# Another order of the work, and other PSUM banks, where step 0 passes to step 1 of a fused attention and expert kernel

## The chip, the cores and the metric

The kernel runs on one core of one Trainium2 chip. Its time is the device time in microseconds (us), the median of three runs. The core has five engines, each with its own queue, which it works through in order: TensorE (PE in the profile, with its weight loads shown as PEld), VectorE (DVE), ScalarE (ACT), GpSimd (POOL) and SyncE (SP), which issues DMAs. Engines wait for each other by semaphores: an instruction ends with a count, and another engine's queue stands still until that count is reached.

## What is computed

The input is 16 sequences of 128 tokens with 128 features, and a context of the same shape. Two layers follow each other, cut here to what matters:

```python
# layer 0: autocorrelation mixing (FFT, top-k shifts), then a low-rank feed forward with gelu
# layer 1: cross-attention
attn = softmax(Q @ K.T / sqrt(128));  x = x + (attn @ V) @ Wo + bo
# layer 1: routed experts, two iterations
logits = gelu(xf @ w_r1 + b_r1) @ w_r2 + b_r2           # the router
top_p, top_i = top_k(softmax(logits), 2)                # 2 of 8 experts per token
for _ in range(2):
    ctx = concat([integrated, v])
    shared = gelu(ctx @ w_s1 + b_s1) @ w_s2 + b_s2      # parts alpha, beta, gate
    routed = gelu(ctx @ expert_w1[e] + b1) @ expert_w2[e] + b2
    v_next = sigmoid(alpha) * v - softplus(beta) * (x - mu)
    x_next = x + 0.1 * sigmoid(gate) * v_next           # then a refinement of x_next
```

Only tokens' own two experts count, weighted by their probabilities, and a halting network scales the refinement.

## The kernel before

The 2048 tokens are worked on in four chunks of 512 columns (`NCH = 4`, chunks 0 to 3). The attention half runs chunk by chunk. The expert half runs in eight steps `s` (two iterations of four chunks). A step does three things.

- `hidden(s)` on TensorE: five tiles of 128 hidden units (j = 0 to 3 for pairs of experts, and `HT` = 4 for the shared network), three products each, in PSUM banks 6 and 7 or 7 and 6 in turn. ScalarE takes each through a gelu (`hidden_gelus`, L583). That counts up `hid` for an expert tile and `hsu` for the shared one.
- VectorE masks each tile by the experts that a token chose (`kept`, L1031) and splits the result into a high and a low half (`high` and `lower`; counts `hhi` and `hlo`). In steps 1 to 3 (`MOVED`) the low halves of tiles 2 and 3 are made by DMAs instead.
- `controls(s, part)` on TensorE (L1708) multiplies the halves with the second weights, for the parts BETA, GATE and, in the second iteration, ALPHA. It works through six tiles i = 1 to 6. Two masks per j make i = 1, 2 of j = 1, i = 3, 4 of j = 2, i = 5, 6 of j = 3. Each tile is a `high(i)` of two matmuls and a `low(i)` of one. Tile j = 0 and the shared network stand in `row_tiles` and `shared`. The sum lies in three banks, 3 to 5 or 0 to 2 in turn, and ScalarE reads it (`squashed`). The argument `between` names functions that stand ahead of a given i. "BETA 0" below is `controls(0, BETA)`.

Everything is written out by hand: each engine's order is the order of its code. The attention of chunk 3 and the routing of chunks 2 and 3 are not done when the steps begin. Their small steps stand in the `between` tables of BETA 0, GATE 0 and BETA 1:

- `ln_tok` transposes a chunk (count `tok_ps`), `ln_stats` on VectorE takes its mean and variance (`lve`), GpSimd raises it to the power -0.5 (L477, count `lrs`), `ln_spread` on TensorE spreads it over the partitions, `center` subtracts the mean (ScalarE's `center_evac`, count `cx`), and `ln_scale` on VectorE multiplies (count `zn`).
- `router1`, its gelu, `router2` and `logits` (count `lg`) make the router's result, and `route` on VectorE picks two experts.
- `expand(c)` spreads the chosen experts' numbers over the partitions and `expand_evac` copies them (count `idx`). `expand_weights(c)` and `weights_evac` (count `cb`) do so with their weights, which GpSimd's `weigh` makes after ScalarE's `second_exp`. `slot_masks` and `state_split` on VectorE prepare the inputs of `hidden`.

`busy` issues matmuls without a use, ahead of a wait.

## Time and profile before

| what | before |
|---|---|
| median of three runs | 336.68 us (336.48 to 337.09) |
| the profiled execution's own time | 337.09 us |
| its span, first to last instruction | 335.3 us |
| TensorE busy | 315.3 us, 94% of the span |
| VectorE busy | 264.6 us, 79% |
| ScalarE busy | 194.7 us, 58% |
| GpSimd busy | 45.7 us, 14% |
| chain of work that ended last | PE 75%, DVE 15%, ACT 5% |
| mean granted TensorE clock | 0.990 |

The expert steps begin near 118 us. BETA 0, GATE 0, BETA 1 and GATE 1, which the change touches, fill 118 to 168 us. A timeline row gives the start in us, the duration in us, the engine, the line, what is written from what, how many instructions are merged, and in brackets the idle time ahead of it with the instruction that ended it. The duration of a matmul is modelled and overlaps the next; the distance between two starts is what counts.

### The profile page before, as it was taken

What the parts mean: (1) busy time and instruction counts of PE and PEld (TensorE: products, weight loads), DVE (VectorE), ACT (ScalarE), POOL (GpSimd) and SP (SyncE); (2) the same over time, 40 slices, a digit from 0 to 9 for tenths busy, and PEclk for the clock granted to TensorE, in tenths of its full rate; (3) what the DMA queues carried; (4) which work ended last, traced back from release to release, by engine and by line L of the source; (5) the groups of instructions that cost most, each with busy time, mean ns of one, the idle gap of its engine ahead of it and who ended that gap; (6) DMA issues with size and microseconds to landing.
All of it is one profiled execution on the core that took longest, in us unless ns stands there. A gap on an engine that the chain in (4) does not pass through costs nothing.

```text
span 335.3 us, 4378 instructions
## 1 busy us (share of the span) xinstructions
PE 315.3 (94%) x1482; PEld 222.4 (66%) x1490; DVE 264.6 (79%) x541; ACT 194.7 (58%) x307; POOL 45.7 (14%) x55
## 2 busy tenths in 40 slices
PE   4989999989999989986989999999999999998995
PEld 4764598555466557664757767777767777766763
DVE  1472847676668997979999889999987996999693
ACT  3410123545869657688887867648367546635733
POOL 0030012112111610239710121001001000000000
PEclk9978999999999999999999999999999999999999
DMA  7999970000000000063170651001001000000001
GB/s 259 428 421 313 269 289 0 0 3 1 0 0 2 0 3 0 0 194 60 63 180 11 188 95 33 0 0 33 0 1 33 1 0 28 5 0 31 2 0 63
DMA packets 13173, 25.21 MB, mean 75 GB/s; under 512 B 608, under 2 KB 9056, under 8 KB 11872
## 3 DMA queue, kind: packets, MB, share of 16 engines
q1 hardware_dynamic: 11712, 20.75, 17.2%
q0 software_dynamic: 1440, 4.19, 6.8%
q8 instruction: 12, 0.20, 0.2%
q14 instruction: 9, 0.07, 0.1%
HBM read 16.55 MB, written 1.05 MB: 52 GB/s over the span
## 4 chain that ended last, share of the span: by engine, by line
PE 75%; DVE 15%; ACT 5%; issue 3%; DMA 1%; DVEq 0%; ACTq 0%
PE ps L1379 71%; PE ps L1479 1%; DVE ring L1041 1%; DVE hm_even L1060 1%; DMA pA<-in_packA 1%; DVE st L828 1%; ACT ring L555 1%; PE ps L1596 1%; ACT L555 1%; DVE a L844 1%; PE ps L1500 1%; PE ps L1466 1%; DVE hm_even L1053 1%; ACT hB L547 1%; DVE ctxT L1270 1%
## 5 line engine op out<-in xcount | busy, mean ns | idle before, releaser
L1379 PE MATMUL ps<-hm_even,ew_hi 128*128 128x512 f32 (+1 forms) x152 | 49.7, 421 | 1.9 <-ACT xi L533 1.2
L1379 PE MATMUL ps<-hm_odd,ew_hi 128*128 128x512 f32 (+1 forms) x148 | 47.6, 421 | 0.0
L1379 PEld LDWEIGHTS ps<-hm_even,ew_hi 128*128 128x128 f32 (+1 forms) x152 | 26.3, 188 | 8.5 <-issue 2.4
L1379 PEld LDWEIGHTS ps<-hm_odd,ew_hi 128*128 128x128 f32 (+1 forms) x148 | 25.7, 189 | 5.5 <-issue 0.5
L607 ACT ACTIVATE hid<-ps,pB 128x512 f32<-128x512 f32 x32 | 21.8, 688 | 11.0 <-PE ps L1379 10.3
L477 POOL TENSOR_TENSOR zz<-zz,mhalf 128x4 f32<-128x4 f32 x12 | 14.8, 1236 | 95.8 <-DVE zz L933 95.8
L1379 PE MATMUL ps<-hm_even,ew_lo 128*128 128x512 f32 (+1 forms) x72 | 25.3, 392 | 0.0
L1379 PE MATMUL ps<-x_hi,w1x_hi 128*128 128x512 f32 x40 | 18.6, 466 | 3.9 <-ACT hid L607 2.0
L1379 PE MATMUL ps<-hm_odd,ew_lo 128*128 128x512 f32 (+1 forms) x64 | 22.3, 394 | 0.0
L1041 DVE SCALAR_TENSOR_TENSOR ring<-ring,pB,hid 128x1024 f32<-128x1024 bf16 x16 | 20.5, 1282 | 0.6
L1379 PE MATMUL ps<-zz,pB 128*128 128x512 f32 (+3 forms) x52 | 19.5, 504 | 0.5 <-DVE zz L1314 0.5
L547 ACT ACTIVATE hB<-ps 128x512 f32<-128x512 f32 x16 | 9.3, 596 | 16.9 <-PE ps L1379 16.9
L1379 PE MATMUL ps<-ring,a 128*128 128x512 f32 x32 | 17.4, 698 | 1.0 <-DVE a L844 1.0
L1379 PE MATMUL ps<-x_lo,w1x_hi 128*128 128x512 f32 x40 | 15.9, 397 | 0.0
L1379 PE MATMUL ps<-x_hi,w1x_lo 128*128 128x512 f32 x40 | 15.8, 394 | 0.0
L1379 PE MATMUL ps<-zz,wz 128*128 128x512 f32 x32 | 15.4, 601 | 0.3 <-ACT hB L547 0.3
L658 ACT ACTIVATE kv<-ps 128x1024 f32<-128x1024 f32 x15 | 15.3, 1020 | 0.0
L1379 PEld LDWEIGHTS ps<-b,ring 128*128 128x128 f32 x128 | 14.7, 192 | 0.6 <-issue 0.5
L1379 PE MATMUL ps<-b,ring 128*128 128x128 f32 x128 | 15.0, 276 | 0.0
L1379 PE MATMUL ps<-hB,wz 128*128 128x512 f32 x32 | 14.9, 594 | 0.0
L1379 PEld LDWEIGHTS ps<-hm_even,ew_lo 128*128 128x128 f32 (+1 forms) x72 | 12.4, 188 | 2.2
L1379 PEld LDWEIGHTS ps<-zz,pB 128*128 128x128 f32 (+2 forms) x52 | 8.9, 182 | 7.2 <-issue 5.4
(323 smaller groups left out, 758.6 us busy)
## 6 DMA issues: line engine op xcount, KB each, us to landing
ring<-in_fc1b SPq DMA_DIRECT2D x4, 1024.0 KB, 17.9
ring<-in_fc2a SPq DMA_DIRECT2D x4, 1024.0 KB, 7.1
hm_odd<-hm_odd SPq DMA_DIRECT2D x4, 512.0 KB, 2.9
packC<-in_packC SPq DMA_DIRECT2D x1, 1152.0 KB, 9.1
pB<-in_packB SPq DMA_DIRECT2D x1, 1077.0 KB, 8.3
ctxT<-in_ctxT SPq DMA_DIRECT2D x2, 512.0 KB, 6.3
xtok<-in_xtok SPq DMA_DIRECT2D x1, 1024.0 KB, 8.9
xT<-in_xT SPq DMA_DIRECT2D x1, 1024.0 KB, 10.9
```

Of the source, the lines that this page charges most:

```text
L477: pool.tensor_tensor(lrs[:, n, :], lve[:, n, :], mhalf[:, 0:BPC], ALU.pow)\
L547: act.activation(hB[:, c % 2, f, :], bank[2 + f % 2][:, :], ACT.Gelu_apprx_tanh)\
L555: act.activation(prob[:, c % 2, j, :], prob[:, c % 2, j, :], ACT.Exp, bias=nmax[:, c % 2, j:j + 1], accum_out=psum_[:, c % 2, j:j + 1])\
L607: act.activation(hid[:, j, :], hid_bank(s, j), ACT.Gelu, bias=W("eb1", j, j + 1)).then_inc(sem("hid"), 1)
L658: act.activation(out[:, 1:3], group_ps(n)[:, 1:3], f, scale=scale).then_inc(sem("squash"), 1)
L828: dve.bn_stats(st[:, b, :], xtok[:, b, :]).then_inc(sem("st"), 1)
L844: dve.tensor_tensor(a1[:, :, :], a1[:, :, :], wcol[:, 0, :].unsqueeze(2).to_broadcast([128, KC, D]), ALU.mult).then_inc(sem("a1s"), 1)
L1041: dve.scalar_tensor_tensor(hm[j % 2], idx[:, c, :, :], W("tile_expert", j, j + 1), hid[:, j, :].unsqueeze(1).to_broadcast([128, 2, CH]), A ...
L1053: dve.tensor_copy(high_of(s, j), hm[j % 2]).then_inc(sem("hhi"), 1)
L1060: dve.tensor_tensor(low_of(s, j), hm[j % 2], high_of(s, j).bitcast(F), ALU.subtract)\
L1270: link(dve.scalar_tensor_tensor(al, al, 1.0, last_w[:, 0], ALU.add, ALU.mult))
L1379: return pe.matmul(out, lhsT, rhs, start=start, stop=stop)
```

## The change

It touches none of the arithmetic. In PSUM it gives tiles of step 1's `hidden` bank 7 alone, moves the last `ln_tok`, `ln_spread`, `center` and router of chunk 3 to bank 6, and adapts the waits. In the order it does this:

- `ln_spread("rt", 2)` stands ahead of BETA 0, not inside it. On VectorE `att_add(2)` stands behind the scores and the maximum of chunk 3, and `kept(0, 3)` ahead of `att_norm(3)`.
- `expand_weights(0)` leaves BETA 0 and stands behind GATE 0, with `router2(3)` ahead of it and `expand(2)` behind it, both of which stood in BETA 1.
- `ln_tok("rt", 3)` stands directly behind `expand(1)`, and `router1(3)` ahead of `hidden(1, (3,))`.
- VectorE's order in step 1 is another one.
- In BETA 1 `hidden_first`, `hidden_rest` and `expand(3)` stand one place earlier. `expand_weights(1)` stands ahead of GATE 1, and `refinement` and `halt` stand one place or more earlier in it.
- ScalarE's `second_exp(3, 1)` stands behind BETA 1's `squashed`, with GpSimd's `weigh(3, 1)` behind step 2's DMAs.

```diff
@@ banks
-                return bank[((2, 3), (7, 6))[s][order(s).index(j) % 2]]
+                return bank[((2, 3), (7, 7))[s][order(s).index(j) % 2]]
-            return (bank[4], bank[4], bank[0], bank[3])[c]
+            return (bank[4], bank[4], bank[0], bank[6])[c]
-            return bank[4] if c == NCH - 1 else bank[5]
+            return bank[6] if c == NCH - 1 else bank[5]
-            return bank[3] if n == 3 * NCH - 1 else bank[n % 2]
+            return bank[6] if n == 3 * NCH - 1 else bank[n % 2]
@@ ScalarE
-            weights_evac(0, 2, 3)
             squashed(0, BETA)
             expand_evac(1, 7, 6)
             hidden_gelus(1, (1,))
             center_evac(3)
-            hidden_gelus(1, (0, 2, 3))
+            hidden_gelus(1, (0, 2))
             r1_gelu(3)
-            hidden_gelus(1, (HT,))
+            hidden_gelus(1, (3, HT))
+            weights_evac(0, 7, 6)
+            expand_evac(2, 7, 6)
             state_high(2)
-            expand_evac(2, 7, 6)
             squashed(0, GATE)
             second_exp(1, 2)
-            second_exp(3, 1)
...
                     expand_evac(3, 7, 6)
+                    weights_evac(1, 7, 6)
...
                 if s == 1:
-                    weights_evac(1, 7, 6)
+                    second_exp(3, 1)
@@ VectorE, hidden_masked(1)
-                    lower(s, 1)
-                    ln_scale("rt", 3)
-                    lower(s, 0)
                     kept(s, 2)
                     high(s, 2)
+                    ln_scale("rt", 3)
+                    lower(s, 1)
                     kept(s, 3)
                     high(s, 3)
+                    logits(3)
+                    lower(s, 0)
                     state_split(s + 1)
-                    logits(3)
@@ VectorE, ahead of the steps
             kept(0, 1)
-            att_add(2)
             att_scores(3)
             att_max(3)
+            att_add(2)
@@ TensorE, waits
                 if n == 3 * NCH - 1:
-                    pe.wait_ge(sem("squash"), 2)
+                    pe.wait_ge(sem("idx"), 4)
...
-                    if at >= 2:
+                    if s == 1:
+                        pe.wait_ge(sem("hid") if at else sem("idx"), HT + at if at else 3)
+                    elif at >= 2:
                         pe.wait_ge(sem("hid"), HT * s + at - 1)
@@ TensorE, order
             hidden(0, (2, HT))
+            ln_spread("rt", 2)
...
                         att_v(3)
                         router1(2)
-                        pe.wait_ge(sem("hid"), HT)
-                        pe.wait_ge(sem("hsu"), 1)
-                        expand_weights(0, 2, 3)
                         router2(2)
...
                     def hidden_3():
+                        router1(3)
                         hidden(1, (3,))
-                        router1(3)
...
+                    router2(3)
                     hidden(1, (HT,))
                     pe.wait_ge(sem("hid"), 2 * HT)
                     pe.wait_ge(sem("hsu"), 2)
+                    pe.wait_ge(sem("lg"), 4)
+                    expand_weights(0, 7, 6)
+                    pe.wait_ge(sem("cb"), 2)
                     expand(2, 7, 6)
+                    continue
...
-                controls(s, BETA, between={1: {2: routed_3, 3: expand_2, 5: hidden_first, 13: hidden_rest, 16: expand_3},
+                controls(s, BETA, between={1: {3: hidden_first, 5: hidden_rest, 13: expand_3},
...
                 if s == 1:
-                    controls(s, GATE, between={3: weights_1, 5: refinement, 6: halt})
-                else:
-                    controls(s, parts(s)[1], refinement, {4: halt})
+                    weights_1()
+                controls(s, parts(s)[1], refinement, {4: halt})
```

VectorE before, in step 1 behind `kept(1, 1)`: L1053 and L1060 are the high and low half of a tile, L946 is `ln_scale`, L1041 a `kept`, L1051 a negated high half.

```order
L1041 SCALAR_TENSOR_TENSOR ring<-ring,pB,hid 128x1024 [waits hlo,idx,hid]
L1053 CAST hm_odd<-ring 128x1024 [waits hm,consts]
L1060 TENSOR_TENSOR hm_odd<-ring,hm_odd 128x1024 [waits hhi]
L946 TENSOR_TENSOR xi<-xi,ps 128x512 [waits cx,spread_ps]
L1068 TENSOR_TENSOR hm_odd<-hid,hm_odd 128x512 [waits hhi_0,hid]
L1041 SCALAR_TENSOR_TENSOR wz<-ring,pB,hid 128x1024 [waits hlo,hid]
L1051 TENSOR_SCALAR hm_odd<-wz 128x1024 [waits hm]
```

The same place of the changed kernel, whose lines are numbered three lower:

```order
L1038 SCALAR_TENSOR_TENSOR ring<-ring,pB,hid 128x1024 [waits hlo,idx,hid]
L1038 SCALAR_TENSOR_TENSOR wz<-ring,pB,hid 128x1024 [waits hlo,hid,consts]
L1048 TENSOR_SCALAR hm_odd<-wz 128x1024 [waits hm]
L943 TENSOR_TENSOR xi<-xi,ps 128x512 [waits cx,spread_ps]
L1050 CAST hm_odd<-ring 128x1024 [waits hm]
L1057 TENSOR_TENSOR hm_odd<-ring,hm_odd 128x1024 [waits hhi]
```

`ln_scale` of chunk 3 now stands behind `kept(1, 2)` and its high half, where it stood behind the halves of tile 1.

TensorE before, from the last product of `hidden(1, (3,))` into BETA 1: `xi,pB` is `router1(3)`, `pB,a` is `router2(3)`, `ident_h,tif` is `expand(2)`.

```order
L1379 MATMUL ps<-x_lo,w1x_hi 128x512
L1379 MATMUL ps<-xi,pB 32x512 [waits zn]
L1379 MATMUL ps<-hm_even,ew_hi 128x512 [waits hhi]
L1379 MATMUL ps<-hm_even,ew_lo 128x512
L1379 MATMUL ps<-hm_even,ew_hi 128x512 [waits hlo]
L1379 MATMUL ps<-x_hi,w1x_hi 128x512 [waits hid,xlo,w1x_lo]
L1379 MATMUL ps<-x_hi,w1x_lo 128x512
L1379 MATMUL ps<-x_lo,w1x_hi 128x512
L1379 MATMUL ps<-hm_odd,ew_hi 128x512 [waits zn,hhi,cx,squash]
L1379 MATMUL ps<-hm_odd,ew_lo 128x512
L1379 MATMUL ps<-hm_odd,ew_hi 128x512 [waits hlo]
L1379 MATMUL ps<-pB,a 128x8 [waits r1]
```

The changed kernel, from its `router2(3)` into BETA 1: `pA,cf` is `expand_weights(0)`.

```order
L1376 MATMUL ps<-pB,a 128x8 [waits r1]
L1376 MATMUL ps<-pB,a 128x8 x3
L1376 MATMUL ps<-x_hi,w1x_hi 128x512 [waits hid,xlo,w1x_lo]
L1376 MATMUL ps<-x_hi,w1x_lo 128x512
L1376 MATMUL ps<-x_lo,w1x_hi 128x512
L1593 MATMUL ps<-pA,cf 128x128 [waits lg,cf2,hsu,hid]
L1593 MATMUL ps<-pA,cf 128x128 x7
L1376 MATMUL ps<-ident_h,tif 128x128 [waits tif,others,cb]
L1376 MATMUL ps<-ident_h,tif 128x128 x7
L1376 MATMUL ps<-hm_odd,ew_hi 128x512 [waits hhi,squash]
```

The router's second half, the weights and the experts' numbers now stand in a row between GATE 0 and BETA 1, each behind a wait for another engine.

ScalarE of the changed kernel, from BETA 1's `squashed` to `refine1(0)`:

```order
L654 ACTIVATE kv<-ps,pB 128x512 [waits part_ps]
L655 ACTIVATE kv<-ps 128x1024
L567 ACT_TABLE_LOAD
L567 ACTIVATE rt<-rt 128x4 [waits dl]
L707 ACT_TABLE_LOAD
L707 ACTIVATE zz<-ps,pB 128x512 [waits f1_ps] x2
```

The second table load and the exponential of chunk 3 (L567) are new at this place; before, the weights' copies stood here and one table load.

## Rows read from the trace of the kernel before

**Rows 1.** The page's first part: busy us, share and instructions of each engine.

```profile
PE 315.3 (94%) x1482; PEld 222.4 (66%) x1490; DVE 264.6 (79%) x541; ACT 194.7 (58%) x307; POOL 45.7 (14%) x55
```

**Rows 2.** Windows: us, then busy us by engine, PE clock, DMA share, GB/s.

```profile
176.00:335.00 159.00, 154.44 (x692) 112.78 (x695) 138.87 (x155) 98.42 (x138) 5.15 (x6) 1.00 0.11 28
```

**Rows 3.** Waits of PE, 110 to 176 us: total us, times, longest us.

```profile
PE ps L1379 <- ACT hid L607: 2.0, 1, 2.0
PE ps L1379 <- DVE xtok L1028: 1.7, 2, 0.9
...
PE ps L1379 <- DVE hm_even L1060: 0.5, 1, 0.5
```

**Rows 4.** Timeline of PE, opening of BETA 0 to `expand(1)` in GATE 0.

```profile
113.82 0.66 PE L1479 MATMUL ps<-pA,xT 128*128 128x128 f32 x4
...
117.91 0.47 PE L1379 MATMUL ps<-hm_even,ew_hi 128*128 128x512 f32 x1 [1.18 <-ACT xi L533]
...
124.82 1.09 PE L1596 MATMUL ps<-pA,cf 128*128 128x128 f32 x8
...
132.09 0.62 PE L1379 MATMUL ps<-ident_h,tif 128*128 128x128 bf16 x8
```

**Rows 5.** Timeline of DVE, 112 to 118 us: scores of chunk 3, variance of chunk 2.

```profile
112.70 1.12 DVE L956 SCALAR_TENSOR_TENSOR ring<-ps,zz,ring 128x128 f32<-128x128 f32 x4
...
117.61 0.17 DVE L933 TENSOR_SCALAR zz<-lmv 128x4 f32<-128x4 f32 x1
```

**Rows 6.** Timeline of POOL, the power -0.5 of two chunks.

```profile
110.34 2.00 POOL L477 TENSOR_TENSOR zz<-zz,mhalf 128x4 f32<-128x4 f32 x1 [8.61 <-DVE zz L933]
...
117.92 1.56 POOL L477 TENSOR_TENSOR zz<-zz,mhalf 128x4 f32<-128x4 f32 x1 [1.22 <-DVE zz L933]
```

**Rows 7.** Timeline of ACT, 132 to 164 us.

```profile
132.53 1.08 ACT L575 ACTIVATE ring<-ps 128x512 bf16<-128x512 f32 x2 [0.93 <-PE ps L1379]
...
148.31 1.28 ACT L570 ACT_TABLE_LOAD   x1
...
151.48 0.69 ACT L605 ACTIVATE hm_even<-ps,pB 128x512 fp32r<-128x512 f32 x1
...
158.36 0.64 ACT L636 ACTIVATE x_hi<-xi 128x512 fp32r<-128x512 f32 x1
...
161.50 1.02 ACT L658 ACTIVATE kv<-ps 128x1024 f32<-128x1024 f32 x1
162.81 1.09 ACT L581 ACTIVATE hB<-ps 128x512 f32<-128x512 f32 x2 [0.29 <-PE ps L1596]
```

**Rows 8.** Timeline of DVE in step 1: `ln_scale(3)`, `kept(1, 2)` and its high half.

```profile
139.13 0.68 DVE L946 TENSOR_TENSOR xi<-xi,ps 128x512 f32<-128x512 f32 x1
...
140.33 1.28 DVE L1041 SCALAR_TENSOR_TENSOR wz<-ring,pB,hid 128x1024 f32<-128x1024 bf16 x1
141.64 0.69 DVE L1051 TENSOR_SCALAR hm_odd<-wz 128x1024 fp32r<-128x1024 f32 x1
```

**Rows 9.** Timeline of PE, `hidden(2)`, BETA 1's `shared`, and `hidden(3)`.

```profile
147.74 0.59 PE L1379 MATMUL ps<-x_hi,w1x_hi 128*128 128x512 f32 x1 [0.86 <-DVE xtok L1028]
...
152.89 0.47 PE L1379 MATMUL ps<-x_hi,w1x_hi 128*128 128x512 f32 x1 [2.01 <-ACT hid L607]
...
157.70 0.39 PE L1379 MATMUL ps<-hsh,ws_hi 128*128 128x512 f32 x1
...
168.90 0.59 PE L1379 MATMUL ps<-x_hi,w1x_hi 128*128 128x512 f32 x1 [0.84 <-DVE xtok L1028]
```

**Rows 10.** Windows, columns as in rows 2: early, and behind the longest wait.

```profile
22.00:24.00 2.00, 1.65 (x2) 0.84 (x3) 1.36 (x5) 0.00 (x0) 0.00 (x0) 0.50 0.99 406
...
152.00:156.00 4.00, 3.03 (x12) 2.10 (x12) 3.93 (x3) 3.10 (x6) 3.81 (x3) 1.00 0.33 61
```

**Rows 11.** Timeline of PE: the same eight matmuls at the lower and at the full clock.

```profile
22.35 6.72 PE L1379 MATMUL ps<-ring,a 128*128 128x512 f32 x8 [1.00 <-DVE a L844]
...
29.77 3.60 PE L1379 MATMUL ps<-ring,a 128*128 128x512 f32 x8
```

More of the change, by code:

```diff
@@ L315, in center_bank @@
         def center_bank(c):
-            return bank[4] if c == NCH - 1 else bank[5]
-        def spread_bank(which, c):
-            return bank[5] if (which, c) == ("rt", NCH - 1) else bank[6]
+            return bank[6] if c == NCH - 1 else bank[5]
         def tok_bank(n):
-            return bank[3] if n == 3 * NCH - 1 else bank[n % 2]
+            return bank[6] if n == 3 * NCH - 1 else bank[n % 2]
         def routed(c):
@@ L488, in _ @@
                     weigh(1, 2)
+                if s == 2:
                     weigh(3, 1)
@@ L945, in ln_scale @@
                     out = x = xi[:, ck(c)]
-                dve.tensor_tensor(out, x, spread_bank(which, c)[:, :], ALU.mult).then_inc(sem("zn"), 1)
+                dve.tensor_tensor(out, x, bank[6][:, :], ALU.mult).then_inc(sem("zn"), 1)
             def att_scores(c):
@@ L1225, in _ @@
             ln_stats("rt", 2)
+            kept(0, 3)
             att_norm(3)
-            kept(0, 3)
             lower(0, 3)
@@ L1497, in ln_spread @@
                 if at == 2 * NCH - 1:
-                    pe.wait_ge(sem("squash"), 2)
+                    pe.wait_ge(sem("cx"), NCH)
                 for j in range(BPC):
-                    last = pe.transpose(spread_bank(which, c)[:, j * 128:(j + 1) * 128],
+                    last = pe.transpose(bank[6][:, j * 128:(j + 1) * 128],
                                         lrs[:, n, j:j + 1].to_broadcast([128, 128]), ident)
@@ L1795, in controls @@
                     if n == 0:
-                        pe.wait_ge(sem("cb"), 2)
-                    if n == 2:
-                        pe.wait_ge(sem("lg"), NCH)
+                        pe.wait_ge(sem("hid"), HT)
                     shared(True)
@@ L1848, in attended @@
                         probs_t(3)
-                        ln_spread("rt", 2)
                     def valued():
@@ L1862, in expand_1 @@
                         expand(1, 7, 6)
+                        ln_tok("rt", 3, "x3")
                     def hidden_1():
-                        ln_tok("rt", 3, "x3")
                         hidden(1, (1,))
```

22 lines of the change are left out of this document (7 added, 15 removed).

## The prediction

> **What bounds the kernel now.** I read the busy shares first. TensorE is busy for 315.3 us, 94% of the span, VectorE 79%, ScalarE 58% [rows 1]. Then the windows: from 176 us to the end TensorE is busy for 154.44 of 159.00 us [rows 2]. So a delay that TensorE has at 176 us finds no idle time behind it in which to vanish, and the end moves by as much. Next the waits between 110 and 176 us, where the change lies. The reader is to see that there are few and what they are: 2.0 us for a gelu, 1.7 us in two waits for masks, 0.5 us for a low half [rows 3], and 1.18 us ahead of BETA 0 [rows 4]. They sum to 5.4 us. A better order could win back part of that and no more. The question is what waits the new order makes.
>
> The way of reckoning: I walk along TensorE's queue with the distances between starts in the timeline, and at each wait ask when the releaser is done, by its engine's own order and durations. The shift is the new time of a place less the old one. Hand-overs between engines take 0.03 to 0.2 us in these timelines.
>
> **Opening of BETA 0.** VectorE now does the scores and the maximum of chunk 3 (1.1 and 0.6 us to the next starts) before `att_add(2)`. The scores need GpSimd's power, done at 110.34 + 2.00 = 112.34 [rows 6]; they started at 112.70 [rows 5] and can start at 112.45. `att_add(2)` so ends at about 114.9. TensorE's `ln_tok` of chunk 2, which needs it, started at 113.82 [rows 4] and now waits until 115.0: 1.2 us. This eats the idle 1.18 us that stood ahead of BETA 0, so TensorE is free at 117.9 as before. But there it now stands before `ln_spread` of chunk 2, which needs the variance (ended at 117.78 before [rows 5], some 0.4 later now) and 1.56 us of GpSimd [rows 6]: 118.2 + 0.1 + 1.56 = 119.9. BETA 0 starts at 120.4, not 117.91. The price of the power is unsure: the two rows have 1.56 and 2.00 us. I take the row of the same chunk. In return the spread is gone from inside BETA 0 (0.45 us), so is the wait of 0.5 for the low half, and so is `expand_weights(0)`, 1.0 us from its start at 124.82 to the next [rows 4]. The last one hid the router's gelu. Without it TensorE waits about 0.85 us for that gelu before `router2(2)`. Together: +2.5 - 0.75 - 0.5 - 1.0 + 0.85, where 0.75 is what the spread and its wait took, and some seams of under 0.1 us: **shift +0.8 us** by the time of `expand(1)`, 132.09 to 132.9. VectorE, some 0.7 us later too, has the routing of chunks 1 and 2 done 0.8 us before that, so nothing waits there.
>
> **GATE 0.** `ln_tok(3)` now follows `expand(1)` at once, in bank 6, and waits for both copies of `expand_evac(1)`. ScalarE starts them 0.44 us after TensorE's `expand` and takes 1.08 [rows 4, 7]: TensorE waits 1.2 us. The tiles of step 1's `hidden` share bank 7, so each waits for the gelu before it; other work of about 1.6 us stands between them, and only tile 2, behind tile 0's two gelus, waits, 0.45 us. Then comes the largest step. `router1(3)` stands ahead of tile 3 of `hidden` and needs `ln_scale(3)`. On VectorE `ln_scale(3)` now stands behind `kept(1, 2)` and its high half, and `kept(1, 2)` needs the gelu of tile 2, which TensorE has only just finished. The chain from the end of tile 2 is the gelu 0.69 [rows 7], `kept` 1.28, high half 0.69 less an overlap of 0.08, `ln_scale` 0.68 [rows 8], and about 0.3 of hand-overs: 3.6 us. TensorE has 0.7 us of work in that time (tile 5 of GATE 0): it waits **2.9 us**. Before, `ln_scale(3)` stood ahead of `kept(1, 2)` and was done at 139.81 [rows 8], ahead of need. GATE 0 ends near 147.4 against 142.2, and ScalarE's tanh with it.
>
> **Between GATE 0 and BETA 1.** `router2(3)` and `hidden(1, (HT,))` run until 149.0, then `expand_weights(0)` needs both gelus of the shared tile: TensorE waits 1.6 us. It runs 0.8 us, and `expand(2)` uses the same banks and waits until the weights are copied, which by my estimate ends 1.75 us after their start: the first bank's four transposes and the hand-over, some 0.65, and two copies, 1.09 [rows 7]. That is 1.0 us more. ScalarE then copies `expand(2)` (1.08), makes `state_high(2)` (0.64 [rows 7]), VectorE splits and makes the masks, two passes of 0.7 as in [rows 8]: about 3.2 us, hand-overs included, after `expand(2)` ends at 152.8. TensorE has two tiles of BETA 1, 1.4 us, before `hidden(2)`: it waits 1.8 us where it waited 0.86 [rows 9]. `hidden(2)` starts at 156.05, not 147.74: **shift +8.3 us**. As a cross-check: new waits 1.2 + 0.45 + 2.9 + 1.6 + 1.0 + 1.8 = 8.95, less the old 0.86, less the 0.93 us of high halves that now stand behind `hidden(2)`, plus 0.8 of `expand_weights`, on top of +0.8, is +8.8; the 0.5 between the two are seams of 0.1 us at moved transposes, which I can't place.
>
> **BETA 1.** ScalarE reads GATE 0 until 156.0, loads a table (1.28 [rows 7]), does one exponential where it did two (0.28 less), loads the gelu's table, and has the first tile's two gelus done at 160.1. `hidden(2, (2,))` so starts at 160.25, against 152.89 [rows 9]: +7.4. The high halves of tiles 5 and 6, 0.93 us, now fill the place behind `hidden(2)`, but `expand(3)` needs the shared gelu as before, at the same distance, so only the filling changes. The low halves stand behind it all. `shared` starts at 165.6 against 157.70: **+7.9 us**.
>
> **GATE 1.** `expand_weights(1)` now stands ahead of it, at 166.9, and ScalarE copies the weights until 168.6, ahead of BETA 1's softplus. Behind such copies stand `state_high` and the softplus: 158.36 to 162.52 before [rows 7], 4.2 us, of which 0.1 overlaps the copies. Then come the table for the exponential 1.28, the exponential 0.28, the gelu's table 1.28 and the gelu 0.69: the first refinement gelu is done at 168.6 + 4.1 + 3.5 = 176.2. TensorE, with row tiles 1.5, `refinement` 1.4, `shared` 0.35 and three tiles 2.1 from 167.7 on, stands before `halt` at 173.0: it waits **3.3 us**. After `halt` and three tiles, `hidden(3)` starts at 179.1. The masks' wait of 0.84 that stood ahead of it [rows 9] is covered now, as VectorE has them at 177. 179.1 - 168.90 = **+10.2 us**. ScalarE and VectorE are later by 11.0 and 10.9 us there, but before that refinement is needed again TensorE has several us in hand, so TensorE's own shift goes to the end. `weigh(3, 1)`, behind the DMAs of step 2, is done some 1.7 us before `expand_weights(3)` wants it, by the same walk.
>
> Sum for the profiled execution: 337.09 + 10.2 = 347.3; its span 335.3 becomes 345.5. The execution is 0.4 us above the median. From 336.68 I get **347.0 us**, 0.1 added for seams.
>
> **What the clock may add.** The granted clock is 0.50 at 22 to 24 us [rows 10] and 1.00 from 176 us on [rows 2], that is 1.2 and 2.4 GHz. Ahead of the low stretch stood an idle 1.00 us [rows 11] behind matmuls of eight columns. The eight matmuls behind it took 6.72 us against 3.60 for the same eight at the full clock [rows 11]: 3.1 us lost. The wait of 2.01 us [rows 9] left the clock at 1.00 [rows 10]. Waits of 2.9 and 3.3 us occur nowhere in this trace in the midst of work, so it is open whether they keep it. The Trainium skill (TensorE: Matmul & The Clock Gate, the part on the clock gate) says that the throttled state is the default and that activity releases it; by that rule one of the two waits could cost the slow stretch, and the time would be the rival's below, where without it the sum stands.
>
> **Rivals.**
> - *The clock falls at one of the long waits.* Price 3.1 us [rows 11], time 350.1. For it: both waits exceed what the trace shows at full clock. Against it: 2.0 us did nothing. Chance 0.17.
> - *One long chain is not met.* If `ln_scale(3)` is ready when `router1(3)` comes, or if the gelu's chain in GATE 1 is, 2.9 or 3.3 us go: 343.9. Against it: both engines work in order, and the durations are of instructions that stay the same. For it: in a walk over 60 us one place may be misread. Chance 0.14.
> - *Faster.* The high halves behind `hidden(2)` and the earlier `refinement` would fill part of the idle time of 5.4 us. If the producers kept their old times, the 2.0 and 0.9 us ahead of `hidden(2)` [rows 3] would shrink by the 0.9 us and the 0.8 us of moved work, and the time be 335.0. The point is `kept(1, 2)`: this decides only if VectorE reaches `ln_scale(3)` by 141.9 us, 2.9 us sooner than I find. Chance 0.04.
> - *The moves cancel.* The early shift is the only one and the rest hides: 336.7 + 0.8 = 337.5 or less. Chance 0.03.
>
> **How the numbers follow.** The forecast of 347.0 has a chance of 0.62. Its own bounds are -1.5 (a power of 1.0 us less and seams on my side) and +1.5 (a power of 2.0, hand-overs of 0.2 at twelve waits). To hold 8 in 10 the range takes in the missed chain and the clock: 343.2 to 350.6. A difference of 0.2%, 0.7 us, is about what can be told from none. Slower by more than that: 0.62 + 0.17 + 0.14 and most of the last rival, 0.94; same 0.02; faster 0.04.
>
> **What would show it.** In the profile after, TensorE's longest waits should be one ahead of `router1(3)` (released by VectorE's `ln_scale`) and one ahead of the halt product (released by ScalarE's refinement gelu), about 3 us each, both in place of the 2.0. `hidden(2)` should start near 156, `hidden(3)` near 179. ScalarE has one table load more. A clock below 1.00 between 140 and 185 us would show the first rival. If VectorE's `ln_scale(3)` ends before 142 us, or if `expand(2)` starts before 149, the walk is wrong in its middle part.

## The result, and the profile after

| what | before | after |
|---|---|---|
| median | 336.58 us (336.29 to 337.09) | 351.71 us (351.40 to 353.63) |
| ratio to before | | 1.046 (95% interval 1.042 to 1.050) |
| profiled execution, its span | 337.09 us, 335.3 us | 353.62 us, 351.8 us |
| mean granted clock | 0.990 | 0.970 |

The change costs 15.1 us, where I forecast 10.3. All medians here are of fast executions, which leaves out one slow execution each of `a_fill2` (541.60 us, clock 0.563; with it the median would be the 347.88 us that later expectations use), of `b_full_late` (363.28 us, 0.845) and of the kernel before (625.42 us). The page of the kernel after, its first part and the rows of TensorE and of its clock in 40 slices:

```profile
PE 322.1 (92%) x1490; PEld 227.6 (65%) x1490; DVE 264.3 (75%) x541; ACT 196.4 (56%) x308; POOL 46.0 (13%) x55
...
PE   4989999899998698678969999999999999999996
...
PEclk9989999999999789978989999999999999999999
```

The work is the same, yet TensorE shows 322.1 us busy against 315.3 [rows 1]: matmuls that took longer. The second row has the idle slices between 114 and 185 us, the third has dips of the clock in the same place. From 192 us on nothing is lost or won back, as in [rows 2]. Windows of the kernel after (us, busy us of PE, PEld, DVE, ACT, POOL, clock, DMA share, GB/s):

```profile
119.00:119.50 0.50, 0.00 (x0) 0.00 (x0) 0.50 (x1) 0.50 (x2) 0.50 (x1) 0.74 0.00 0
...
120.00:124.00 4.00, 3.58 (x11) 2.93 (x12) 1.46 (x2) 0.83 (x2) 0.27 (x1) 0.50 0.01 2
...
153.00:153.50 0.50, 0.00 (x0) 0.00 (x0) 0.19 (x1) 0.50 (x2) 0.00 (x0) 0.88 1.18 221
...
154.00:160.00 6.00, 5.31 (x22) 3.83 (x20) 1.29 (x4) 4.22 (x7) 0.88 (x1) 0.50 0.65 170
...
180.50:181.00 0.50, 0.19 (x1) 0.19 (x2) 0.47 (x2) 0.50 (x2) 0.00 (x0) 0.69 1.34 262
...
181.00:184.00 3.00, 3.00 (x8) 2.32 (x9) 0.92 (x3) 1.60 (x3) 0.00 (x0) 0.50 1.01 280
...
192.00:351.00 159.00, 154.97 (x697) 112.92 (x695) 139.74 (x156) 98.85 (x139) 6.34 (x8) 1.00 0.11 27
```

The clock fell three times behind 110 us, each time within a wait of TensorE. At 119.2 us the wait was the one at `ln_spread(2)`, and at 180.6 us the last moments of the one at the halt product. The second fall, at 153.3 us, did not follow at once on the wait at `router1(3)`: that wait ended at 147.78 us with the clock at 1.00, and the clock fell 5.5 us later, within the wait of 1.41 us at `expand_weights(0)`. TensorE's timeline after:

```profile
147.78 1.04 PE L1376 MATMUL ps<-xi,pB 128*32 128x512 f32 x2 [2.78 <-DVE xi L943]
...
153.70 1.94 PE L1593 MATMUL ps<-pA,cf 128*128 128x128 f32 x8 [1.41 <-ACT hsh L590]
```

All the waits stand in the list of TensorE's waits after, 110 to 192 us (total us, times, longest us), against [rows 3]:

```profile
PE ps L1376 <- ACT zz L707: 3.1, 1, 3.1
PE ps L1497 <- POOL zz L473: 3.1, 1, 3.1
PE ps L1376 <- DVE xi L943: 2.8, 1, 2.8
PE ps L1593 <- ACT hsh L590: 1.4, 1, 1.4
PE ps L1376 <- ACT hid L604: 1.3, 2, 1.0
PE ps L1476 <- ACT ring L572: 1.0, 1, 1.0
PE ps L1476 <- DVE xT L985: 1.0, 1, 1.0
PE ps L1376 <- ACT a L560: 0.8, 1, 0.8
PE ps L1376 <- ACT hB L578: 0.7, 1, 0.7
```

Waits of the walk, each with the releaser that it named: the halt product, `ln_spread(2)`, `router1(3)`, `expand_weights(0)`, the tiles of `hidden`, `ln_tok(3)`, `ln_tok(2)`, `router2(2)`, `expand(2)`. One of the walk is missing, the 1.8 us ahead of `hidden(2)`: TensorE comes there late from the slow matmuls of the second fall. With the clock at its full rate it is there, 1.58 us (`f2_early`, below). The chain that holds `router1(3)`, in VectorE's timeline after, which answers to [rows 8]:

```profile
145.12 1.28 DVE L1038 SCALAR_TENSOR_TENSOR wz<-ring,pB,hid 128x1024 f32<-128x1024 bf16 x1 [3.62 <-ACT hid L604]
146.44 0.69 DVE L1048 TENSOR_SCALAR hm_odd<-wz 128x1024 fp32r<-128x1024 f32 x1
147.05 0.68 DVE L943 TENSOR_TENSOR xi<-xi,ps 128x512 f32<-128x512 f32 x1
```

VectorE itself stands idle for 3.62 us until the gelu of tile 2 is there, with `ln_scale(3)` queued behind. The chain that holds the halt product, in ScalarE's timeline after, behind BETA 1's softplus:

```profile
177.25 1.28 ACT L567 ACT_TABLE_LOAD   x1
178.55 0.20 ACT L567 ACTIVATE rt<-rt 128x4 f32<-128x4 f32 x1
178.77 1.28 ACT L707 ACT_TABLE_LOAD   x1
180.06 1.27 ACT L707 ACTIVATE zz<-ps,pB 128x512 f32<-128x512 f32 x2
```

Both are as forecast. The third long wait, 3.1 us at `ln_spread(2)`, is not: I had walked it at 2.0 us (117.9 to 119.9). It lasts longer because GpSimd's power does. GpSimd's timeline after, the powers of chunks 1 and 2, against 2.00 and 1.56 us [rows 6]:

```profile
109.83 1.99 POOL L473 TENSOR_TENSOR zz<-zz,mhalf 128x4 f32<-128x4 f32 x1 [8.61 <-DVE zz L930]
...
117.77 2.50 POOL L473 TENSOR_TENSOR zz<-zz,mhalf 128x4 f32<-128x4 f32 x1 [2.50 <-DVE zz L930]
```

**A second way to compare traces.** The low stretch of the clock near 22 us is 6.8 us long in the trace before and 3.4 us in the one after, and among kernels with the same code up to there the power of chunk 1 starts between 108.96 and 110.38 us. This blurs medians. So I also use the **tail**: the span less the start of the power of chunk 1, behind which all edits but one lie. It is 335.3 - 110.34 = 225.0 us before and 351.8 - 109.83 = 242.0 us after: +17.0 in these two executions.

### The profile page after: what moved, and what is told of

It is laid out like the page before. It is cut to its first block, busy times and chain, and to the rows that moved or that the text cites. A ratio compares the mean times of both kernels' runs of the same rounds, so it can differ in the third digit from the quotient of the medians.

```text
span 351.8 us, 4385 instructions
## 1 busy us (share of the span) xinstructions
PE 322.1 (92%) x1490; PEld 227.6 (65%) x1490; DVE 264.3 (75%) x541; ACT 196.4 (56%) x308; POOL 46.0 (13%) x55
## 4 chain that ended last, share of the span: by engine, by line
PE 72%; ACT 10%; DVE 9%; issue 5%; POOL 2%; DMA 1%; DVEq 0%; ACTq 0%; POOLq 0%
PE ps L1376 68%; POOL zz L473 2%; PE ps L1476 1%; PE ps L1593 1%; DMA pA<-in_packA 1%; ACT hid L604 1%; DVE st L825 1%; ACT ring L552 1%; ACT L707 1%; ACT L654 1%; ACT L567 1%; ACT L552 1%; PE ps L1497 1%; DVE a L841 1%; PE ps L1463 1%
## 5 line engine op out<-in xcount | busy, mean ns | idle before, releaser
L1376 PE MATMUL ps<-hm_even,ew_hi 128*128 128x512 f32 (+1 forms) x152 | 50.8, 429 | 0.0
L1376 PEld LDWEIGHTS ps<-hm_even,ew_hi 128*128 128x128 f32 (+1 forms) x152 | 27.4, 195 | 5.1
L1376 PE MATMUL ps<-ring,a 128*128 128x512 f32 x32 | 16.0, 654 | 1.0 <-DVE a L841 1.0
L925 DVE BATCH_NORM_STATS2 lst<-ps 128x6 f32<-128x128 f32 x48 | 10.6, 283 | 6.5 <-PE ps L1476 6.5
L1376 PE MATMUL ps<-hB,wz 128*128 128x512 f32 x32 | 14.9, 594 | 0.0
```

What stands on the lines that cost most here:

```text
L925: dve.bn_stats(lst[:, n % 2, j, :], t[:, j * D:(j + 1) * D]).then_inc(sem("lst"), 1)
L1376: return pe.matmul(out, lhsT, rhs, start=start, stop=stop)
```

## The experiments

The theories at the start: **C**, the waits are as walked and the rest is the clock; **W**, the low clock costs little and the waits are longer than walked.

### Filling the waits

Matmuls without a use keep TensorE busy in a wait and leave its end where it is: from `expand(1)` to `ln_tok(3)` TensorE takes 1.66 us in the kernel after and with that wait filled (`f2_early`). `a_fill` fills four waits of the changed kernel, `a_fill2` these and four more (eight, where its expectation says seven):

```diff
+            pe.wait_ge(sem("lst"), BPC * 10)
+            busy(11, bank[1])
             ln_spread("rt", 2)
...
                     def hidden_3():
+                        pe.wait_ge(sem("squash"), 2)
+                        busy(10, bank[3])
                         router1(3)
```

The others are 5 ahead of `expand_weights(0)` and 12 ahead of `halt()`, and in `a_fill2` 4, 3, 4 and 2 ahead of `ln_tok(2)`, `router2(2)`, `ln_tok(3)` and `expand(2)`.

> The changed kernel with 11 matmuls without a use ahead of ln_spread(2), 10 ahead of router1(3), 5 ahead of expand_weights(0) and 12 ahead of the halt product, each fewer than fit into the wait that stands there (3.1, 2.8, 1.4 and 3.1 us at 0.23 us a matmul). Theory C (the waits are as walked, the rest is the clock): the granted clock stays 1.00 in the three stretches where it was 0.50 (119 to 126, 153 to 160, 181 to 184 us), the waits stay, and the time falls from 351.7 by 2.4 + 1.0 + 1.5 = 4.9 to 346.8 us, which is near the walked 347.0. Theory W (the clock costs little, the waits are simply longer than walked): 351.2 to 352.2 us.

Measured: 349.25 us, ratio 1.037 (1.034 to 1.041). Neither value. The clock is at 1.00 behind the filled waits, but low in two places where it was not before; windows of this kernel:

```profile
115.00:118.00 3.00, 3.00 (x7) 2.02 (x7) 2.97 (x11) 2.97 (x9) 0.81 (x1) 0.50 0.00 0
128.00:131.00 3.00, 3.00 (x9) 2.03 (x8) 2.76 (x9) 0.97 (x1) 0.00 (x0) 0.57 0.00 0
```

TensorE's timeline of this kernel shows what stands ahead of each: matmuls of eight columns and a wait of 0.8 to 1.0 us. The same matmuls and the same waits stand in the kernel after (112.33 and 114.42 us, 129.52 us), and there the clock stayed at 1.00 behind them. So they do not decide by themselves either.

```profile
111.75 1.05 PE L1376 MATMUL ps<-pB,a 33*128 33x8 f32 x8
...
113.84 0.66 PE L1476 MATMUL ps<-pA,xT 128*128 128x128 f32 x4 [1.03 <-DVE xT L985]
...
127.11 1.06 PE L1376 MATMUL ps<-pB,a 33*128 33x8 f32 x8 [0.77 <-ACT a L560]
```

> The changed kernel with matmuls without a use (busy) in seven of its waits: the four of the earlier filled kernel, and also ahead of ln_tok(2) (4 of 512 columns), router2(2) (3), ln_tok(3) (4) and expand(2) (2). The waits themselves end when they did, so only the clock's part can go. Theory C (what I did not foresee is the clock, in every low stretch, also in the two that the earlier filled kernel still had at 114.8 to 118.3 and 128.2 to 131.9 us): the mean granted clock comes back to 0.990, the value of before, and the time to 347.0 to 347.5 us, what the walk along the queue gave. Theory W (the walk left out about 2 us of waits, and the earlier filled kernel's 349.25 us is what is left without the clock's part): the two short stretches cost nothing to speak of, and the time stays at 349.0 to 349.5 us whatever the clock shows.

Measured: 347.81 us, ratio 1.034 (1.032 to 1.035), clock 1.00 from 26 us to the end. C's side, but not its number: the tail is 345.8 - 108.96 = 236.8 us, 11.9 above before, where I had walked 10.2. So of the +17.0 in the profiled executions 5.1 us is the clock (241.97 - 236.84), and the walk itself lacks 1.7 us.

### The clock in the kernel before

```diff
-                        busy(2, bank[0])
```

> The kernel before without the two busy matmuls that stand in its longest wait: the idle stretch ahead of tile 2 of hidden(2) grows from 2.0 to about 2.6 us and nothing else moves. Theory C, in the form that an idle of this length lets the clock fall: the granted clock shows 0.50 for some us behind 152.9 us, and the time rises by 1 to 3 us, to 338 to 340 us. If an idle of 2.6 us behind dense work does not do it, the clock stays at 1.00 there and the time at 336.8 us within 0.3; then the falls in the changed kernel need longer waits or waits that lie close together.

Measured: 336.71 us, ratio 1.000 (0.999 to 1.001). The wait grew to 2.50 us and the clock behind it stayed at 1.00; timeline and window of this kernel:

```profile
152.56 0.47 PE L1379 MATMUL ps<-x_hi,w1x_hi 128*128 128x512 f32 x1 [2.50 <-ACT hid L607]
```

```profile
152.00:156.00 4.00, 3.28 (x12) 2.10 (x12) 3.93 (x3) 3.10 (x6) 3.81 (x3) 1.00 0.23 43
```

The next one fills the early stretch, where the clock is low in the kernel before too [rows 10, 11]:

```diff
             for b in range(B):
+                if b in (5, 10):
+                    mm(bank[4][:, :], wqk, ctxT[:, 0:CH])
                 last = mm(bank[0][:, b * DH:(b + 1) * DH], xT[:, b * S:(b + 1) * S], A("wq8"))
```

> The kernel before with two matmuls of 512 columns without a use between the 32 matmuls of eight columns of the autocorrelation's query product (17.7 to 21.35 us), where its one low stretch of the clock begins (21.8 to 28.3 us). They take about 0.9 us, as long as the idle 1.00 us behind them. Theory C (a low stretch begins where a run of small matmuls and an idle stretch meet, and costs what its matmuls take longer, here up to 3.1 us): the clock shows 1.00 at 22 to 28 us, and the time falls by 1.5 to 3 us, to 333.8 to 335.3 us. Theory W (the low stretch lies beside something that ends as late anyway, such as the DMA of the next weights, 1.0 of the DMA engines' share in this stretch): the clock rises and the time stays at 336.8 us within 0.4. Or the clock falls all the same, and the time is 336.8 us as well, which would say nothing on its price.

Measured: **335.20 us, ratio 0.995 (0.994 to 0.997)**, faster than both kernels. The eight matmuls of [rows 11] took 3.68 us, not 6.72, and the power of chunk 1 starts at 107.85, 2.5 us sooner. But the medians differ by 1.6 us only, and the tail, 333.4 - 107.85 = 225.6 us, is 0.6 us longer than before: another low stretch has come. Windows and a wait of this kernel:

```profile
22.00:28.00 6.00, 6.00 (x24) 3.44 (x24) 1.95 (x6) 0.00 (x0) 0.00 (x0) 1.00 1.01 393
...
151.00:154.00 3.00, 3.00 (x9) 2.29 (x8) 2.90 (x4) 1.38 (x2) 2.73 (x4) 0.50 0.03 5
```

```profile
150.38 0.47 PE L1379 MATMUL ps<-x_hi,w1x_hi 128*128 128x512 f32 x1 [2.03 <-ACT hid L607]
```

The same work with the same wait of 2.0 us that left the clock alone in the kernel before [rows 9, 10], 2.5 us earlier in time, and here it fell. With 2.50 us of waiting it had not fallen either. So a wait's length alone does not tell whether the clock falls. `b_full` fills that wait too (`busy(9, bank[0])` for 2, and `busy(4, bank[1])` ahead of BETA 0), and `f2_early` is `a_fill2` with the early edit, so that both kernels can be compared at the full clock.

> The kernel before with the two early matmuls without a use of the last experiment (335.2 us), four more in the idle 1.18 us ahead of BETA 0, and nine instead of two in the wait ahead of tile 2 of hidden(2). The last experiment lost the low stretch at 22 us and got one at 151 to 154.8 us instead, behind the same wait of 2.0 us that left the clock alone in the kernel before. Theory C (each low stretch costs about half its length wherever it lies): with both gone the clock shows 1.00 from 20 us on, and the time is 334.3 us within 0.3. Theory W (what TensorE gains in the second half is lost again at waits for others): 335.2 us within 0.3 although the clock is up.

Measured: 334.63 us, ratio 0.994 (0.993 to 0.996), just above C's number: the low stretch in the midst was worth 0.6 us. The mean clock is 0.998 to 1.00 in five of six executions. In the sixth, the profiled one, the early fall came all the same (0.50 from 23.7 to 27.2 us) and the time was 337.08 us. Its tail, 335.3 - 110.39 = 224.9 us, is that of the kernel before. TensorE's timeline has no wait ahead of that fall:

```profile
22.49 1.42 PE L1379 MATMUL ps<-pA,xT 128*128 128x8 f32 x12
23.76 5.36 PE L1379 MATMUL ps<-ring,a 128*128 128x512 f32 x8
```

> The filled changed kernel with the same two early matmuls, so that the clock is at 1.00 over its whole length too. From the start of GpSimd's power of chunk 1 to the end its trace has 345.8 - 108.96 = 236.8 us, the kernel before 335.3 - 110.34 = 225.0 us. If this difference, 11.9 us, is what the order costs at the full clock, this kernel takes 11.9 us more than the kernel before with the clock filled, 346.2 to 346.6 us. If instead the filled changed kernel owed some us to the clock's early part (its clock there was better than that of the kernel before), it stays at 347.5 us or more. My walk along the queue, 10.2 us and 0.9 for the slower power, has 345.4 to 345.8.

Measured: 346.66 us, ratio 1.030 (1.028 to 1.031), at the upper edge of the number for 11.9 us of order. Windows of this kernel:

```profile
20.00:110.00 90.00, 86.85 (x440) 56.53 (x441) 59.69 (x216) 39.70 (x76) 14.32 (x13) 1.00 0.34 107
110.00:344.00 234.00, 224.27 (x1028) 161.99 (x1033) 196.50 (x267) 148.18 (x214) 31.17 (x36) 1.00 0.15 37
```

**At the full clock the new order costs 346.66 - 334.63 = 12.0 us.** The clock takes 351.71 - 346.66 = 5.0 us of the kernel after and 336.80 - 334.63 = 2.2 us of the kernel before (336.80 in that comparison), the early stretch included in both. So the difference of 14.9 us between these medians (15.1 with the first comparison's) is 12.0 of order and 2.9 of clock. The tails agree on the order: 344.7 - 107.86 = 236.8 us for `f2_early` and 224.9 for `b_full`, 11.9 apart.

### GpSimd's power

`f2_norm` is `a_fill2` with 7 filling matmuls for 11 and this edit; `b_norm` is the reverse edit alone in the kernel before:

```diff
-            kept(0, 3)
             att_norm(3)
+            kept(0, 3)
```

> The changed kernel with its seven waits filled (347.88 us, the clock at 1.00 there), and on VectorE att_norm(3) ahead of kept(0, 3) again, as in the kernel before; 7 instead of 11 filling matmuls ahead of ln_spread(2), since the wait should be shorter. The question is GpSimd's power of chunk 2: 1.56 us in the kernel before, 2.50 us in every trace of the changed one. Theory P (VectorE's masking pass kept(0, 3), 1.28 us, which the change puts right beside the power, slows it): the power takes 1.56 us again, the wait ahead of BETA 0 is 0.9 us shorter, and the time 346.9 to 347.1 us. Theory Q (the power's duration hangs on something else, such as when it starts or what GpSimd did before): 2.50 us stays, and the time stays at 347.9 us within 0.3.

> One part of the change alone in the kernel before: on VectorE kept(0, 3) ahead of att_norm(3), so that it starts as GpSimd's power of chunk 2 does. Theory P, seen once in the changed kernel (1.55 us without and 2.50 us with this neighbour): the power takes 2.5 us instead of 1.56. In the kernel before ln_spread(2) stands inside BETA 0 behind other work, so that at most 0.5 us of it shows in the time: 336.8 to 337.3 us. If the power keeps its 1.56 us, the neighbour alone does not do it.

GpSimd's timeline, first of the one, then of the other:

```profile
118.32 1.55 POOL L473 TENSOR_TENSOR zz<-zz,mhalf 128x4 f32<-128x4 f32 x1 [2.50 <-DVE zz L930]
```

```profile
117.07 2.51 POOL L477 TENSOR_TENSOR zz<-zz,mhalf 128x4 f32<-128x4 f32 x1 [1.22 <-DVE zz L933]
```

P in both directions: what VectorE runs beside it sets the duration. The times say less. `f2_norm` has 347.38 us, between the two numbers, ratio 1.032 (1.030 to 1.034); its executions lie between 346.74 and 348.67 us. Its tail is 346.3 - 110.38 = 235.9, 0.9 less than `a_fill2`, as P has it. `b_norm` has 336.54 us, ratio 1.000 (0.999 to 1.001): in the kernel before other work covers the longer power. Its tail is 334.8 - 109.48 = 225.3, 0.4 more than before, but its profiled execution also had a low stretch of the clock at 152.6 to 156.1 us, so this 0.4 prices neither.

Eight of nine earlier powers of this size take 1.01 us each in the kernel before, the ninth 1.21. The masking pass beside the power, after (`kept(0, 3)`) and before (the first of [rows 6]):

```profile
117.53 1.28 DVE L1038 SCALAR_TENSOR_TENSOR ring<-ring,pB,hid 128x1024 f32<-128x1024 bf16 x1
```

```profile
110.19 1.28 DVE L1041 SCALAR_TENSOR_TENSOR ring<-ring,pB,hid 128x1024 f32<-128x1024 bf16 x1
```

The Trainium skill (SBUF — State Buffer, SBUF: two separate sides) says that a VectorE instruction with two inputs in SBUF and a GpSimd instruction that reads SBUF exclude each other over a shared pair of ports, and that the one that starts first keeps it for its whole length. By that rule, and by my estimate, the power would take the rest of the pass and then its own 1.01 us. That is 117.53 + 1.28 - 117.77 + 1.01 = 2.05 us after, where 2.50 were measured, and 110.19 + 1.28 - 110.34 + 1.01 = 2.14 us before, where 2.00 were measured. The trace agrees with most of the lengthening; the 0.45 us that the first sum lacks stay open.

### Undoing one part at a time

First on the changed kernel as it is. `a_rt3`, on VectorE in `hidden_masked(1)`:

```diff
+                    ln_scale("rt", 3)
                     kept(s, 2)
                     high(s, 2)
-                    ln_scale("rt", 3)
```

> The changed kernel with ln_scale(3) ahead of kept(1, 2) on VectorE; nothing else. Theory C: the wait of 2.78 us ahead of router1(3) goes, and with it the low clock at 153 to 160 us, as TensorE is less idle ahead of it; 351.7 less 2.8 less about 1.0 is 347.9 us. Theory W: the wait goes and the clock matters little: 348.9 us. A third theory, that another wait takes its place (the router's gelu, the logits or the state split of step 2): 350.5 or more.

Measured: 348.38 us, ratio 1.034 (1.029 to 1.039). The wait at `router1(3)` is gone, one of 2.0 us for the logits (`PE ps L1593 <- DVE lg L992`) is new. Its four executions lie between 346.07 and 349.85 us, so the median does not choose between the two theories (347.9 and 348.9 us). One part of C it does contradict: the wait of 2.8 us is gone and a low stretch of 6.8 us came all the same, from 150.3 to 157.2 us, behind the wait of 2.0 us. `a_exp` puts `second_exp(3, 1)` back behind `second_exp(1, 2)` and `weigh(3, 1)` back into step 1:

> The changed kernel with second_exp(3, 1) back behind second_exp(1, 2), and weigh(3, 1) back in step 1. ScalarE is then spared a table load and an exponential ahead of the refinement gelus (1.5 us), but waits for the routing of chunk 3 in BETA 1, about 0.8 us. Theory C: the wait ahead of halt falls from 3.1 to about 1.6 us, the clock stays at 1.00 there (1.5 us more), hidden(2) tile 2 is 1.0 us later: 351.7 - 1.5 - 1.5 + 1.0 = 349.7 us. Theory W: 351.7 - 1.5 + 1.0 = 351.2 us.

Measured: 349.79 us, ratio 1.041 (1.038 to 1.045). `halt` waits 1.6 us, not 3.1, and the clock does not fall there any more. But it falls at 115.0 us, where it did not before, so that C's number, 349.7 us, is met in part by chance. `a_spread` puts `ln_spread("rt", 2)` back behind `probs_t(3)` inside BETA 0:

> The changed kernel with ln_spread(2) back inside BETA 0, behind the transposes of the probabilities; VectorE's order stays. Theory C: the wait of 3.06 us ahead of BETA 0 shrinks to about 1, GpSimd's power is covered by BETA 0's first six matmuls in part, and the clock stays at 1.00 until 150 us: expand(1) starts near 132.2 instead of 135.76, time 351.7 - 3.5 = 348.2 us. Theory W: the 2.4 us of the low clock are not got back: 350.6 us.

Measured: 351.37 us, ratio 1.043 (1.038 to 1.048), for both theories a miss. The wait of 3.1 us ahead of BETA 0 is gone, and the profiled execution gains 0.6 us only. A window of this kernel shows why:

```profile
142.00:160.00 18.00, 14.28 (x42) 9.23 (x44) 7.91 (x14) 7.50 (x12) 1.95 (x2) 0.53 0.45 117
```

Where the kernel after had one low stretch of some 7 us, this one has 17 us, from `router1(3)`'s wait to `hidden(2)`, and one of 3.4 us from 115.5 us on. Its four executions lie between 349.12 and 352.98 us, with clocks of 0.980 to 0.961: the part that I undid is worth less than where the falls happen to come. No run of this kernel with the clock held prices that part. That called for the other two edits on the filled kernel, `f2_rt3` and `f2_exp`:

> The filled changed kernel with ln_scale(3) ahead of kept(1, 2) on VectorE, and the filling ahead of router1(3) taken out (8 instead of 5 ahead of expand_weights(0)). With the clock held at 1.00 this prices the largest wait of the walk alone. The wait of 2.8 us at router1(3) goes; the unfilled twin of this kernel showed in its place a wait of 2.0 us ahead of expand_weights(0), where the changed kernel has 1.4. If waits simply add up: -2.8 + 0.6 = -2.2 us, 345.7 us, within 0.5. The rival: the later gelu chain meets TensorE at the halt product or at hidden(2) again, and under 1 us is won, 346.9 us or more.

Measured: 346.52 us, ratio 1.029 (1.027 to 1.030), clock 1.00 from 28.1 us on. That lies between the two numbers. The tail is 344.8 - 110.24 = 234.6 us, 2.3 less than `a_fill2`, where adding up the waits gave 2.2: waits add up once the clock is held. The medians differ by only 1.3, as `a_fill2` had the shorter early stretch in most executions.

> The filled changed kernel with second_exp(3, 1) and weigh(3, 1) at their places of the kernel before, and 5 instead of 12 filling matmuls ahead of the halt product. The unfilled twin showed a wait of 1.6 us there in place of 3.1, and 0.5 us more ahead of hidden(2, (2,)). If waits add up and the clock stays at 1.00: -1.5 + 0.5 = -1.0 us, 346.9 us, within 0.4. The rival: as in the kernel before, where this part alone made no difference (336.78 against 336.79 us), its place is covered and nothing is won, 347.9 us.

Measured: 347.97 us, ratio 1.033 (1.032 to 1.035), tail 346.2 - 109.83 = 236.4, 0.5 less. The halt product still waits 0.47 us with seven filling matmuls fewer, so my -1.5 is there. But the wait ahead of `hidden(2, (2,))` grew by 1.0, not 0.5. ScalarE shows why: ahead of those gelus it waits 0.82 us for VectorE's routing of chunk 3 and then does its exponential:

```profile
158.79 0.21 ACT L566 ACTIVATE rt<-rt 128x4 f32<-128x4 f32 x1 [0.82 <-DVE rt L1010]
```

This part of the change is nearly free. It was so in the kernel before, too:

> One part of the change alone in the kernel before: second_exp(3, 1) stands behind BETA 1's squashed on ScalarE, and weigh(3, 1) behind step 2's DMAs. ScalarE then has one table load (1.28 us) and one exponential (0.28 us) more ahead of the first refinement gelu, and the 0.28 us less ahead of hidden(2)'s gelus. By the walk TensorE in the kernel before has a lead of under 1 us ahead of the halt product (no wait is shown there), so it waits 0.6 to 1.3 us there and the wait of 2.0 us becomes 1.7: together +0.3 to +1.0 us, 337.1 to 337.8 us. The rival: the halt product has a lead of over 1.6 us, nothing waits, and the time is 336.5 us within 0.3. A fall of the clock would add 1 to 3 us to either.

Measured: 336.78 us, ratio 1.000 (0.999 to 1.001); its tail is 335.0 - 109.66 = 225.3, 0.4 more, the lower end of what I had walked, hidden in the median, it seems, by a luckier early stretch (mean clock 0.993 to 0.995 in ten of eleven executions, and 0.990 or less in 28 of 28 of the kernel before). Last, the wait of 2.0 us that stands in the kernel before:

```diff
-5: hidden_first, 13: hidden_rest, 16: expand_3}
+5: hidden_first, 15: hidden_rest, 16: expand_3}
```

> The kernel before with one edit: in BETA 1 hidden_rest (tile 2 and the rest of step 2's hidden) stands two places later, so that 0.93 us of high halves fill a part of the 2.0 us for which TensorE waits for the first tile's gelu. If that wait is an idle that costs its full length, the time falls by 0.4 to 0.9 us, to 335.9 to 336.4 us: what follows hidden_rest (expand(3) and the masks of chunk 3) loses some of its lead. The other way: hidden_rest's own gelus come later by as much, the shared network's gelu with them, expand(3) waits instead, and nothing is won: 336.8 us within 0.3.

> As the kernel beside it, with hidden_rest two places later (and five filling matmuls there instead of nine). That edit alone gave 336.19 against 336.79 us, -0.6. If it adds to the clock's part: 333.7 us within 0.4, the fastest of all. The rival: it gained only by the phase of the clock's early low stretch, since its profiled execution was no faster than that of the kernel before (337.07 against 337.09 us); then 334.3 us, as the kernel beside it.

Measured: `b_late` 336.19 us, ratio 0.999 (0.998 to 1.000). The number is in the range of the theory that the wait is won, but the tail is 335.3 - 110.36 = 224.9, as before. `b_full_late` has 335.27 us, ratio 0.995 (0.994 to 0.997), no faster than `b_full`, and misses both of its numbers; its tail is 224.9 too. So the small gain goes with the early stretch of the clock; the edit moves 1.4 us of the wait for the gelu into other waits. The fastest kernel is `b_full`, 334.63 us.

## Why the prediction was wrong, step by step

The direction held, and so did the walk's waits and their releasers; the sum was short by 4.7 us, and the time lies 1.1 us above my range. Of the 4.7 us, 2.9 are the clock, which the sum had at nothing, and 1.7 are the walk: 12.0 us of order, not 10.3. To read my walk apart from the clock I set it beside TensorE's timeline of `f2_early`, whose starts are 2.48 us early (107.86 against 110.34 at the power of chunk 1):

```profile
118.45 0.62 PE L1499 MATMUL ps<-pA,zz 128*128 128x128 f32 x4 [0.56 <-POOL zz L473]
...
131.21 0.62 PE L1376 MATMUL ps<-ident_h,tif 128*128 128x128 bf16 x8
...
154.61 0.58 PE L1376 MATMUL ps<-x_hi,w1x_hi 128*128 128x512 f32 x1 [1.58 <-DVE xtok L1025]
...
158.73 0.47 PE L1376 MATMUL ps<-x_hi,w1x_hi 128*128 128x512 f32 x1 [1.01 <-ACT hid L604]
...
164.25 0.40 PE L1376 MATMUL ps<-hsh,ws_hi 128*128 128x512 f32 x1
...
175.22 0.50 PE L1376 MATMUL ps<-xn_hi,wh_hi 128*128 128x512 f32 x1 [0.39 <-ACT zz L707]
...
178.15 0.58 PE L1376 MATMUL ps<-x_hi,w1x_hi 128*128 128x512 f32 x1
```

| place | forecast | measured + 2.48 | off by |
|---|---|---|---|
| `expand(1)` | 132.9 | 133.7 | +0.8 |
| `hidden(2)` | 156.05 | 157.1 | +1.0 |
| `hidden(2, (2,))` | 160.25 | 161.2 | +1.0 |
| BETA 1's `shared` | 165.6 | 166.7 | +1.1 |
| `halt` | 176.3 | 177.7 | +1.4 |
| `hidden(3)` | 179.1 | 180.6 | +1.5 |
| end of the span | 345.5 | 347.2 | +1.7 |

- **Opening of BETA 0: its term for the power was mis-sized.** I took 1.56 us, from the same chunk before, and held 2.0 for the upper bound. It took 2.50, 0.94 more, and this sits in every later row. The change moved `kept(0, 3)` beside the power; I had that edit in the diff and walked VectorE's own time for it, but not what it does to GpSimd. The first row of [rows 6] was the hint: it is the longer one, and a masking pass runs beside it (110.19 us). My terms up to `expand(1)` also add up to +1.1 (2.5 - 0.75 - 0.5 - 1.0 + 0.85), and not to the +0.8 that I wrote. It did no harm, by luck: from the start of BETA 0 to `expand(1)` TensorE took 12.4 us, where I had 12.5 and the terms would give 12.8.
- **GATE 0, between the gates, BETA 1: right.** From `expand(1)` to `shared` 0.3 us were added in 33 us. The wait at `router1(3)` was 2.8 for 2.9 forecast, the one at `expand_weights(0)` 1.4 for 1.6, `ln_tok(3)` 1.0 for 1.2, and the one ahead of `hidden(2)` 1.6 for 1.8 in `f2_early`.
- **GATE 1: right but for 0.4 us.** `shared` and the row tiles took 1.57 us to `expand_weights(1)`, not 1.3; the rest is seams. The halt product waited 3.1 for 3.3 forecast.
- **The step that failed: "What the clock may add".** I priced one fall, at one of the two waits ahead of `router1(3)` and `halt`, as a rival of 3.1 us with a chance of 0.17, and left the sum at a clock as before. The kernel after has three falls behind 110 us and not one. In the profiled executions they cost 5.1 us (the tails of the kernel after and of `a_fill2`). In the medians the clock takes 5.0 us of the kernel after, its early stretch included, against 2.2 before: 2.9 us that the sum lacks. The first of the falls comes in the wait at `ln_spread(2)`, which I had walked at 2.0 us and which the longer power made 3.1. The second comes in a wait of 1.4 us, and also in `a_rt3`, without the 2.8 us at `router1(3)`. I argued from one wait of 2.0 us at the full clock; `b_early` and `b_norm` show that the clock does fall behind the same wait when it comes at another moment. So the argument against the rival had no force, and a fall belonged into the sum.
- **The range.** The price of one fall, 3.1 us, is near the 2.9 us net that the medians show. But its upper end held this fall and half a microsecond more, and not the 1.7 us that the walk lacked beside it: 347.0 + 2.9 + 1.7 is 351.6.
- **Rivals.** A missed chain, the faster case and the cancelling moves: none of them came about. The signs that I had named came, two waits of about 3 us and the low clock; a third wait of 3.1 us was not among them.

The Trainium skill (TensorE: Matmul & The Clock Gate, Part 1: The HAM clock gate) says that the throttled state is the default and activity releases it. The trace agrees: the clock comes back only 5.7, 6.5 and 3.3 us after TensorE has begun to work again (work from 120.4, 153.7 and 180.8 us, the full clock from 126.1, 160.2 and 184.1 us).

## What to carry to other kernels

Where a change makes TensorE wait for two or three microseconds in a place where it did not, put the slow matmuls of a fall into the sum, and not only into a rival; several such waits brought three falls here. Which wait it will be can't be told from the waits' lengths. If the waits must stay, matmuls without a use inside them buy the clock back: 3.9 us for the eight waits of `a_fill2`, 5.0 with the early stretch, and 2.2 us in the kernel before. When an edit only reorders one engine, look also at which instruction of the other engines now runs beside it. And to compare kernels whose clock falls by chance, fill the waits first or compare stretches of the trace that begin behind the chance.
